# The first stage of a GNN and expert-layer kernel in another order: roots, range tables, batches and one split of row passes

### What is the reference?

```python
def reference(x, src, dst, W, b, gamma, beta, ...):        # x: 6250 x 512, 106250 edges sorted by dst
    xn = layernorm(x)                                      # (x - mean) / sqrt(var + 1e-5)
    xw = xn @ W.T
    deg = segment_sum(ones(edges), dst, num_segments=6250)
    dinv = where(deg > 0, rsqrt(deg), 0)
    msgs = (dinv[src] * dinv[dst])[:, None] * xw[src]
    h = segment_sum(msgs, dst, num_segments=6250) + b
    h = gelu(batch_norm(h, gamma, beta))
    x = x + h + xn
    # then: layernorm, softmax gate, top 4 of 16 experts (512 -> 256 -> 512), 2 shared experts, added to x
    return x + moe(layernorm(x))
```

### Which lines change?

VectorE's instruction for the variances (mean plus epsilon) goes to GpSimd, which does it and the variances' root ahead of the wait for the degrees. VectorE takes the shift and the two reductions of the tables before its wait for the count's end, the rest of the table work before its wait for the roots, and the cast into dst_f from the head of its program to behind the copy of the degrees. NB, the number of one-hot batches, goes from 896 / 28 = 32 to 30 (840 columns, which cover the 831 with edges). Z_ACT goes from 4 to 3, so VectorE makes four z of a group and ScalarE three.

```diff
@@ -26,9 +26,9 @@
 CPART, CBLK = 128, 7
 CPAD = CPART * CBLK
 OH = 28
-NB = CPAD // OH
+NB = 2 * -(-CHUNKS // (2 * OH))
 GRP = 7
-Z_ACT = 4
+Z_ACT = 3
 BIG = 1000
 YS = 1024.0
 TG = 16
@@ -49,7 +49,7 @@
 MAX_FROM, SPLIT_FROM = 2, 29
 assert ROUTED_SB % 2 == 0 and SHARED == 2 and EXPERTS % 2 == 0 and T == 2 * SHARED_SB - 1 and SHARED_SB % 2 == 1 and KH * D == WL and SPLIT_FROM % 2 == 1 and MAX_FROM == 2 and SPLIT_FROM >= MAX_FROM + NE + 4 and SPLIT_FROM + NE + 2 == T
 assert GROUPS == 4 and 2 * RB <= 512
-assert CPAD >= CHUNKS + RING and CPAD % RING == 0 and NB % 2 == 0 and T == GRP * GRP
+assert CPAD >= CHUNKS + RING and CPAD % RING == 0 and NB * OH <= CPAD and T == GRP * GRP
 
 
 def gnn_ffn(nc, x, src_cols, dst_cols, dst_rows, w_t, b_cols, gamma_cols, beta_cols, gate_t, w1, b1_cols, w2, b2, out):
@@ -503,10 +503,12 @@
             pool.wait_ge(s_const, 12)
             pool.tensor_copy(ident16[:, :], ident[:, :]).then_inc(s_const, 1)
 
+            pool.wait_ge(s_ssq, T)
+            pool.tensor_scalar(veps[:, :], ssq[:, :], 1.0 / D, EPS, ALU.mult, ALU.add).then_inc(s_veps, 1)
+            pool.wait_ge(s_veps, 1)
+            pool.tensor_tensor(rstd[:, :], veps[:, :], mhalf[:, :], ALU.pow).then_inc(s_rstd, 1)
             pool.wait_ge(s_degs, 1)
             pool.tensor_tensor(dinv[:, :], deg[:, :], mhalf[:, :], ALU.pow).then_inc(s_dinv, 1)
-            pool.wait_ge(s_veps, 1)
-            pool.tensor_tensor(rstd[:, :], veps[:, :], mhalf[:, :], ALU.pow).then_inc(s_rstd, 1)
 
             pool.wait_ge(s_tab, 1)
             groups = pool.value_load(toti[0:1, 0:1], min_val=1, max_val=T * CPAD // RING)
@@ -615,7 +617,6 @@
                 dve.wait_ge(s_cdve, n[0])
 
             dve.wait_ge(s_dst, 32)
-            link(nc.vector.tensor_copy(dst_f[:, :], dst_i[:, :]))
             link(nc.vector.tensor_scalar(tmp_i[:, :], dst_i[:, :], 7, None, ALU.logical_shift_right))
             link(nc.vector.tensor_copy(dst_h[:, :], tmp_i[:, :]))
             link(nc.vector.tensor_scalar(tmp_i[:, :], dst_i[:, :], P - 1, None, ALU.bitwise_and))
@@ -635,21 +636,12 @@
                 for k in range(2):
                     dve.wait_ge(s_ohused, 2 * i + k - 1)
                     onehots(i, k)
-            dve.wait_ge(s_deg, 1)
-            nc.vector.tensor_copy(deg[:, :], deg_ps[:, 0:T]).then_inc(s_degs, 1)
-
-            dve.wait_ge(s_ssq, T)
-            nc.vector.tensor_scalar(veps[:, :], ssq[:, :], 1.0 / D, EPS, ALU.mult, ALU.add).then_inc(s_veps, 1)
-            dve.wait_ge(s_dinv, 1)
-            dve.wait_ge(s_rstd, 1)
-            link(nc.vector.tensor_scalar(dinv_ys[:, :], dinv[:, :], 1.0 / YS, None, ALU.mult))
-            link(nc.vector.scalar_tensor_tensor(ysc[:, :], rstd[:, :], YS, dinv[:, :], ALU.mult, ALU.mult))
-            nc.vector.tensor_tensor(ybi[:, :], nmean[:, :], ysc[:, :], ALU.mult).then_inc(s_ysc, 1)
-            dve.wait_ge(s_ysc, 1)
-
             link(nc.vector.tensor_scalar(dr_i[:, :, :], dr_i[:, :, :], 7, None, ALU.logical_shift_right))
             link(nc.vector.tensor_reduce(mn[:, :], dr_i[:, :, :], AX.X, ALU.min))
             link(nc.vector.tensor_reduce(mx[:, :], dr_i[:, :, :], AX.X, ALU.max))
+            dve.wait_ge(s_deg, 1)
+            nc.vector.tensor_copy(deg[:, :], deg_ps[:, 0:T]).then_inc(s_degs, 1)
+            link(nc.vector.tensor_copy(dst_f[:, :], dst_i[:, :]))
             tt = iota_t[0:CPART, :].unsqueeze(2).to_broadcast([CPART, T, CBLK])
             bc = lambda a: a[:, :].unsqueeze(1).to_broadcast([CPART, T, CBLK])
             link(nc.vector.tensor_tensor(cnd[:, 0], tt, bc(mn), ALU.is_ge))
@@ -668,6 +660,12 @@
             link(nc.vector.tensor_scalar(rcol[:, 2:3], rcol[:, 2:3], float(CHUNKS - 1), None, ALU.min))
             link(nc.vector.tensor_scalar(rcol[:, 3:4], rcol[:, 2:3], 1.0, None, ALU.add))
             nc.vector.tensor_tensor(rcol[:, 3:4], rcol[:, 3:4], rcol[:, 1:2], ALU.max).then_inc(s_rcol, 1)
+            dve.wait_ge(s_dinv, 1)
+            dve.wait_ge(s_rstd, 1)
+            link(nc.vector.tensor_scalar(dinv_ys[:, :], dinv[:, :], 1.0 / YS, None, ALU.mult))
+            link(nc.vector.scalar_tensor_tensor(ysc[:, :], rstd[:, :], YS, dinv[:, :], ALU.mult, ALU.mult))
+            nc.vector.tensor_tensor(ybi[:, :], nmean[:, :], ysc[:, :], ALU.mult).then_inc(s_ysc, 1)
+            dve.wait_ge(s_ysc, 1)
             dve.wait_ge(s_rrow, 1)
 
             lo, hi, cnt, many, share, run_a, run_b, mid, off, col = (rrow[:, i, :] for i in range(10))
```

### What did one profiled run look like?

How to read it: one execution, slowest core, us unless ns; L and a number is a source line. 1 busy time by engine, 2 the same in 40 slices (tenths; PEclk the granted TensorE clock), 3 DMA queues, 4 the chain that set the end, 5 groups by cost and what they waited for, 6 DMA issues and landing times.

```text
span 2836.5 us, 59253 instructions
## 1 busy us (share of the span) xinstructions
PE 2103.0 (74%) x13332; PEld 1313.2 (46%) x13333; DVE 1733.3 (61%) x4396; ACT 889.5 (31%) x1823; POOL 1401.8 (49%) x1532
## 2 busy tenths in 40 slices
PE   7406776666666666666578708699999999988887
PEld 7402333333333323333366602367667766756554
DVE  8674555454435555554488889466665655657767
ACT  8360111110100010110377600245544544534333
POOL 1217777776666776677244400233333333357665
PEclk9999999999999999999655555699999999999999
DMA  6077777787767888887244430565665665568887
GB/s 216 0 255 231 254 250 254 251 260 209 222 201 224 276 277 279 277 260 251 75 165 157 159 122 0 192 201 181 199 197 187 192 197 188 194 222 284 263 274 237
DMA packets 232904, 590.85 MB, mean 208 GB/s; under 512 B 30640, under 2 KB 49968, under 8 KB 228144
## 3 DMA queue, kind: packets, MB, share of 16 engines
q0 software_dynamic: 99840, 327.24, 37.8%
q1 hardware_dynamic: 66816, 139.34, 14.0%
q10 hardware_dynamic: 66224, 124.01, 12.4%
HBM read 455.20 MB, written 135.27 MB: 208 GB/s over the span
## 4 chain that ended last, share of the span: by engine, by line
PE 37%; issue 18%; DMA 17%; DVE 15%; POOL 8%; DVEq 3%; ACT 2%; POOLq 0%; ACTq 0%; SPq 0%
DMA arena<-ytab,idx 12%; PE bank L1480 10%; PE bank L1498 10%; PE bank L1354 8%; POOL arena L519 4%; PE bank L1467 4%; DMA arena<-btab,idx 3%; DVE arena L1067 2%; POOL arena L599 2%; POOL r L527 2%; PE bank L1317 2%; PE bank L1370 1%; DVE sel L744 1%; DVE st L834 1%; DVE arena L832 1%
## 5 line engine op out<-in xcount | busy, mean ns | idle before, releaser
L519 POOL DMA_INDIRECT arena<-ytab,idx x832 | 809.5, 973 | 418.9 <-DVE sel L744 258.3
L1354 PE MATMUL bank<-arena,sel 128*128 x1664 | 515.7, 395 | 271.3 <-issue 204.8
L1354 PEld LDWEIGHTS bank<-arena,sel 128*128 x1664 | 160.2, 96 | 625.9 <-issue 576.9
L1480 PE MATMUL bank<-big 128*128 128x256 f16 (+1 forms) x3792 | 437.2, 273 | 13.7 <-issue 12.3
L743 DVE COPY idx<-src_i x832 | 127.8, 154 | 480.9 <-PE bank L1354 356.0
L1480 PEld LDWEIGHTS bank<-big 128*128 128x128 f16 x3792 | 369.6, 98 | 90.5 <-issue 19.7
L1498 PE MATMUL bank<-big 128*128 128x512 f16 x1296 | 297.4, 379 | 0.4 <-DVE big L1002 0.4
L744 DVE TENSOR_SCALAR sel<-iota,tbase,dst_f 128x128 f16 x832 | 280.0, 337 | 0.7
L570 POOL DMA_INDIRECT big<-xntab,idx x220 | 211.0, 959 | 124.4 <-POOL idx L566 89.0
L1142 ACT ACTIVATE agg_ts<-bank 128x512 f32<-128x512 f32 x49 | 29.3, 597 | 753.4 <-PE bank L1363 753.4
L566 POOL COPY idx<-wraw 128x2 int32 (+1 forms) x110 | 20.1, 182 | 487.0 <-DVE big L992 332.3
(11 more groups left out here) (258 smaller groups left out, 2803.5 us busy)
## 6 DMA issues: line engine op xcount, KB each, us to landing
btab<-big ACTq DMA_DIRECT2D x108, 512.0 KB, 4.6
wraw<-in_w ACTq DMA_DIRECT2D x68, 512.0 KB, 7.1
wtab<-wspl ACTq DMA_DIRECT2D x18, 1024.0 KB, 6.0
big<-wtab SPq DMA_DIRECT2D x18, 1024.0 KB, 5.0
arena<-ytab,idx POOLq DMA_INDIRECT x832, 3.7
big<-in_x SPq DMA_DIRECT2D x7, 1792.0 KB, 18.4
ytab<-arena SPq DMA_DIRECT2D x49, 256.0 KB, 2.0
yself<-ytab ACTq DMA_DIRECT2D x49, 256.0 KB
```

The costliest lines, as they stand in the source:

```text
L519: pool.indirect_dma_start(rows[:, k, :], None, ytab, bass.IndirectOffsetOnAxis(ap=idx[:, k:k + 1], axis=0)).then_inc(s_gather[q], 16)
L1354: mm = nc.tensor.matmul(agg_b[par][:, :], w, rows_flat[:, bass.ds(slot * (2 * D) + part * D, D)], start=False, stop=False)
L1480: mm = nc.tensor.matmul(o, w1_parts[:, u, k, m * P:(m + 1) * P], x_hl[:, 0:nq, v, k, :], start=(k == 0 and u == 0 and v == 0), stop=(k == ...
```

### How long did it take before?

| what | us |
|---|---|
| profiled execution's own time, and its span | 2838.28, 2836.5 |
| cast into dst_f, VectorE, from 5.76 to the next instruction at 6.42 | 0.63 busy |
| a pair of one-hot batches, start to start (92.98 to 98.78) | 5.80 |
| copy of the degrees out of PSUM | at 104.44 |
| the three instructions for scale and bias, from 121.23 to 121.95 | 0.72 |
| shift, minimum and maximum of the chunk rows, from 121.95 | 0.63, 1.09, 1.09 busy |
| VectorE's first row pass | at 139.88 |
| a group of seven tiles, start to start (168.89 to 176.64) | 7.75 |
| one row pass on ScalarE, start to start | 0.70 |
| first gather | at 197.22 |

### What happened to the run time?

Change in run time: -0.86%.

| | us |
|---|---|
| before, median of four executions (the three known before and one more) | 2837.91 (2829.53 to 2840.56) |
| after, median of four executions | 2810.42 (2807.12 to 2814.88) |
| ratio after to before, as recorded from all executions | 0.9914, 95% interval 0.9893 to 0.9935 |
| span of the profiled execution, before and after | 2836.5 and 2813.1 |
| first load of the finished table (yself), before and after | 194.27 and 166.76 |

The change takes 27.5 us off the median, 0.97% of it; the recorded ratio says 0.86%, and its interval 0.65 to 1.07%. Either way the kernel became faster by about one per cent. In the profile the first stage ends 27.51 us earlier. The two profiled spans differ by 23.4 us only; the last experiment is about that.

The account below looks back on a forecast made before the run. The prediction took the first stage, which nothing overlaps, as the bound: 24.2 us earlier first row pass + 4.2 row stage - 0.5 longer first group = 27.9 us. It expected 2811 us, between 2806 and 2817.

Parts of the forecast that it names:

- One root off the path: First stage, GpSimd: variances' root (8.18 us) runs under the count, about 89.2 to 97.6, leaving one root on the path.
- The tables off the path: First stage, VectorE: shift and reductions (2.9 us) fit beside the last matmuls, masks to row (6.7 us) inside degrees' root.
- The count: First stage, degree count: 30 batches save a 5.80 us pair, the moved cast 0.66 us; ends near 98.0, 6.5 us earlier.
- The degrees' root: First stage, GpSimd: with one of two roots off the path, it ends near 106.5 instead of 121.1.
- the risks that the prediction named: GpSimd's root slowed by VectorE, gathers falling otherwise; strongest: next stage's gathers and weight loads give back 28 us, about 2840.
- The row stage: End of first stage, ScalarE-bound: one z pass less saves 0.70 us in six groups, 4.2 us, less 0.5 for the first.
- The rest of the kernel: Stages after the first: only moved forward.
- The sum: Whole gain: 24.2 us to the first row pass, plus 4.2, less 0.5 for the longer first group: 27.9 us.

Follow-up runs that it names:

- the last experiment: No edit: the kernels before and after the change each profiled a second time; spans 2842.0 us (before) and 2811.4 us (after), one execution each.

### Why was the prediction right?

**The main cause is the order.** Before, six pieces of work stood in a row between the end of the degree count and the first row pass on VectorE: the degrees' root, the variances' root, the scales, the shift and reductions, the masks up to the row, and the tables' arithmetic. The variances' root needed nothing from the count (its sums were complete at 88.7 us, the degrees only at 104.4), and the table work needed neither root. With the new order alone, batches and passes left as they were, the first stage ended at 176.37 us instead of 194.27, 17.90 us earlier (0.36 of it from the cast moved along with it), and the kernel took 2819.35 us, against 2839.36 for the kernel before, run beside it. With the old order and the new sizes it took 2829.9 us. With everything it takes 2810.42 us against 2837.91, and the first stage ends 27.51 us earlier, at 166.76.

**One root off the path.** Forecast: the variances' root runs under the count and ends before the degrees arrive. It ran from 89.51 to 97.75, and the degrees' root began at 98.54. With the two roots put back in line the stage took 8.66 us longer and the kernel 2820.38 us. The margin was 0.79 us. A count shorter by one more pair of batches (5.8 us) would use it up, and the rest of what it saved would be spent waiting for this root: an estimate from these times, not a run.

**The tables off the path.** Forecast: 9.6 us, of which 2.9 fit beside the last matmuls of the count and 6.7 inside the degrees' root. VectorE was done and waited 1.92 us for that root. With the table work put back behind the scales the stage took 9.60 us longer and the kernel 2819.91 us, though ScalarE had started its rows just as early: its second group waits for stores of tiles that VectorE has first to subtract.

**The count.** Forecast 6.5 us, measured 6.19 (degrees copied at 98.25 instead of 104.44). The two batches gave 5.83, seen between the kernels with 32 and with 30 batches. The cast moved out of the head was put at 0.66 us and gave the rest, 0.36, so this term was too large. The first one-hot comparison starts only 0.52 us earlier (8.54 instead of 9.06), as the first instruction left at the head took 0.73 us where its like had taken 0.63. A comparison beside the variances' root takes 0.06 more, and the copy of the degrees, now behind other VectorE work, follows the last matmul 0.06 later.

**The degrees' root.** Forecast to end near 106.5, it ended at 107.04. It takes 8.50 us with VectorE's cast and masks beside it, and took 8.23 alone. A slower root was among the risks that the prediction named. The cast is enough for it: with the table work put back behind the scales, only the cast stood beside the root, which took 8.50 as well. So moving the cast gained 0.36 us ahead of the degrees and lost about 0.27 behind them. With this and the 0.3 us missing from the count the first row pass came 23.72 us earlier and not 24.2. The Trainium skill, page "SBUF — State Buffer", section "Who interferes with whom", says that VectorE and GpSimd share one pair of SBUF ports as an exclusive lock, taken by a VectorE operation with two SBUF inputs against a GpSimd operation that reads SBUF, and held for the whole instruction. One row here agrees: GpSimd's 128x49 multiply-add, begun at 88.72 inside a one-hot comparison that ran until 89.33, took 0.71 us and ended at 89.43, and took 0.25 us with the roots put back in line, where VectorE was idle beside it. The roots do not agree: VectorE began a two-input comparison at 89.61, just inside the variances' root of 8.24 us, and finished it in 2.08 us instead of 2.02; the next two, at 91.61 and 92.39, took 0.86 and 2.01 us, no more than in the kernel before. The measurement decides: these long roots did not hold VectorE up.

**The row stage.** Forecast: 4.2 us from six groups at 0.70 us each, less 0.5 for one more VectorE pass in the first group. Measured: 7.05 us a group instead of 7.75, 4.24 us from ScalarE's restart to the end of the stage, less 0.45 (5.01 us instead of 4.56 from VectorE's first pass to that restart): 3.79. The stores ran at 261 GB/s, with 260 forecast. VectorE's busy time was misread: the prediction had 5.8 us a group growing to 6.3, but before it was 6.12 (12.24 us in two groups) and after it is 6.57. That stayed under the 7.05 us of ScalarE, so the forecast held, with less room than thought. A second pass moved over would bring less, by estimate: VectorE would come near 7.0 us a group and be the limit itself.

**The rest of the kernel.** Forecast: only moved forward. First stage 27.51 us earlier, medians 27.5 us apart; that these two agree so closely is luck, given how far single executions scatter. The profiled spans alone would say 23.4, because the stage after the experts took 330.8 us in one and 338.7 in the other, less 3.8 us the other way ahead of it; a second profile of the unchanged kernel before took 340.5 there, and had no such 3.8 us. The sum was forecast at 27.9 us; the misses in the count and in the degrees' root are small beside the spread of the whole kernel, in which single executions of the kernel after lie between 2807.12 and 2814.88 us.

### What carries over to other kernels?

Where a stage is a chain of small instructions on several engines, write down for each the time at which its last input is there and the time at which it starts: here the variances' root began 24 us after its sums were complete (88.7 to 112.95), held up by the order of work on VectorE and GpSimd and not by data, and the table work waited for two roots that it doesn't read. Move such work to the time at which its inputs are complete, up to the point where the next piece begins to wait for it. When the total spreads by more than the part that is changed, judge a part by a mark in the trace right behind it (here the first load of the finished table, equal within 0.01 us in two profiles of the same kernel) and not by one profiled span: with the roots back in line one profile spanned 2812.8 us, less than the 2813.1 after the change, though its first stage was 8.66 us longer.

### What did the runs show of the hardware that was not expected?

- The stage after the experts does the same work in every execution, and took 330.8 to 340.7 us in eight profiles of six kernels that differ only in their first stage, at a mean granted clock of 0.95 to 0.98 in it. The one pass at 0.98 was the shortest, and the two at 0.95 took 338.7 and 340.7; between them the clock doesn't order the times (333.3 and 337.1 at 0.97).
- GpSimd's power on 128x49 f32 values takes 8.2 us, some thirty times the 0.25 us of its multiply-add on as many values, and slowed the first of VectorE's comparisons beside it by only 0.06 us. For so short an input it is the longest single instruction of the stage.
